# Forming the keys of a context in a scan loop, and its values later, in the cross-attention stage

### What does this kernel compute?

```python
# layer 0: the scan; one step for each token
h = A_bar * h + B_bar * x_t[..., None]
y_t = jnp.sum(C_t[:, None, :] * h, axis=-1)
...
# layer 1: cross-attention
q = (xn @ w_q).reshape(B, SQ, NUM_HEADS, DIM_HEAD)
kv = context @ w_kv                       # (8, 256, 2048)
k, v = jnp.split(kv, 2, axis=-1)
scores = jnp.einsum('bqhd,bkhd->bhqk', q * SCALE, k)
attn = jax.nn.softmax(scores, axis=-1)
out = jnp.einsum('bhqk,bkhd->bqhd', attn, v).reshape(B, SQ, INNER)
out = out @ w_out + b_out
```

### What was edited?

The loop of chunk 0 forms the four key tiles of a batch only, one in every second step, and copies and stores those alone. TensorE's side of this loop is now a hardware loop over the batches, as those of the chunks 1 to 3 are. The value weights (1 MB) are kept in on-chip memory (`w_xv`), and the context of one batch (`cT`, 256 KB) is loaded a batch ahead. The values of the next batch are formed in the cross-attention, four tiles at mid and late of p = 5 and 6, through bank 7, and VectorE copies them into `x_v`; those of batch 0 are formed ahead of the first scores, behind its queries.

```diff
-        X_MID = {3: ("q", 0), 4: ("q", 2)}
-        X_LATE = {2: "xt", 3: ("q", 1), 4: ("q", 3)}
+        X_MID = {3: ("q", 0), 4: ("q", 2), 5: ("v", 0), 6: ("v", 2)}
+        X_LATE = {2: "xt", 3: ("q", 1), 4: ("q", 3), 5: ("v", 1), 6: ("v", 3)}
...
-                sp.dma_start(x_kT[:, slot].rearrange("p (g a) c -> p g (a c)", a=2), both[:, 0:4, :]).then_inc(x_kv[slot], 16)
-                sp.dma_start(x_v[:, slot].rearrange("p h (g c) -> p (h g) c", c=512), both[:, 4:8, :]).then_inc(x_kv[slot], 16)
+                sp.dma_start(x_kT[:, slot].rearrange("p (g a) c -> p g (a c)", a=2), both).then_inc(x_kv[slot], 16)
+
+            def next_context(b):
+                plan_x.wait_full(sp, ("v", 3), b)
+                nxt = b.near(1).index
+                sp.dma_start(cT[:, :, :], ctx_b[:, bass.ds(nxt, 1)].rearrange("p o k c -> p (o k) c")).then_inc(x_ctx, 16)
...
-                        if s == 0:
-                            keep_kv(i, u)
+                        if s == 0 and u % 2:
+                            keep_kv(i, u // 2)
...
+            def x_values(b, m):
+
+                pl.wait_full(dve, ("v", m), b)
+                pl.frees(dve.tensor_copy(x_v[:, b.slot, m // 2, (m % 2) * 512:(m % 2 + 1) * 512], banks[7][:, :]), ("v", m))
+
...
+                        key = {"mid": X_MID, "late": X_LATE}.get(when, {}).get(p)
+                        if key and key[0] == "v":
+                            x_values(nxt, key[1])
...
+            for m in range(4):
+                x_values(b0, m)
             top(b0, 0)
...
-                    pe.wait_ge(kv_taken, 8 * i + g + 1)
-                    bank = cbank[g % 2]
-                    if g < 4:
-                        for a in range(2):
-                            c = (2 * g + a) * P
-                            ins = product(bank[:, a * S:(a + 1) * S],
-                                          [(w_kv[:, k, c:c + P], ctxT[:, k, bass.ds(i * S, S)]) for k in range(KD)])
-                    else:
-                        h, c = (g - 4) // 2, XI + g % 2 * 512
-                        ins = product(bank[:, :], [(ctxT[:, k, bass.ds(i * S + h * P, P)], w_kv[:, k, c:c + 512]) for k in range(KD)])
+                    pe.wait_ge(kv_taken, 4 * i + g + 1)
+                    for a in range(2):
+                        c = (2 * g + a) * P
+                        ins = product(cbank[g % 2][:, a * S:(a + 1) * S],
+                                      [(w_k[:, k, c:c + P], ctxT[:, k, bass.ds(i * S, S)]) for k in range(KD)])
                     ins.then_inc(kv_full, 1)
...
-                        if s == 0 and not (last and u == 7):
-                            kv_group(i + (u + 1) // 8, (u + 1) % 8)
+                        if s == 0 and u % 2 and not (last and u == 7):
+                            kv_group(i + (u + 1) // 8, (u + 1) % 8 // 2)
...
-                    if s == 0:
-                        for b in range(B - 1):
-                            scan_steps(b, False)
-                    else:
-                        with pe.Fori(0, NS // 2 - 1) as i:
-                            scan_steps(i, False)
+                    with pe.Fori(0, NS // 2 - 1) as i:
+                        scan_steps(i, False)
...
+                if key == ("v", 0):
+                    pe.wait_ge(x_ctx, 16 * (b.index + 1))
                 pl.wait_free(pe, key, b)
+                if name == "v":
+                    c, h = (m % 2) * 512, m // 2
+                    ins = product(banks[7][:, :], [(cT[:, k, h * P:(h + 1) * P], w_xv[:, k, c:c + 512]) for k in range(KD)])
+                    pl.fills(ins, key)
+                    return
...
             def weighted_values(b, p):
+                if p == 0:
+                    pl.wait_freed(pe, ("v", 3), b)
...
-            for key in ["xt"] + [("q", m) for m in range(4)]:
+            for key in ["xt"] + [(name, m) for name in "qv" for m in range(4)]:
                 x_project(b0, key)
```

More of the change, by code:

```diff
@@ L214, in build_program @@
         a_parts = [fsb(f"a_part{j}", [P, KD, D], BF16) for j in range(3)]
-        w_kv = work4[:, :, :].rearrange("p (k a) c -> p k (a c)", k=KD)
+        w_k = work4[:, 0:2, :]
         ret = work4[:, 0, :].rearrange("p (k c) -> p k c", k=KD)
@@ L258, in build_program @@
         x_v = sb("x_v", [P, 2, 2, XI])
+        w_xv = sb("w_xv", [P, KD, XI])
+        cT = sb("cT", [P, KD, S])
         w_o2 = sb("w_o2", [P, NP, D])
@@ L398, in build_program @@
         x_kv = [sem(f"x_kv{j}") for j in range(2)]
+        x_ctx = sem("x_ctx")
         x_max = sem("x_max")
@@ L515, in build_program @@
         plan_x = Plan(b_full, b_free, plan_a.end, staged_x(
-            [(key, 0, 7) for key in ["xt"] + [("q", m) for m in range(4)]] + first_scores,
+            [(key, 0, 7) for key in ["xt"] + [("q", m) for m in range(4)] + [("v", m) for m in range(4)]] + first_scores,
             attention_uses({p: [(key, 1, 7)] for p, key in X_MID.items()},
@@ L523, in build_program @@
         W8 = D * F // P // (NS // 2)
-        kv_d = nc.dram_tensor("kv_d", [B, P, 8, 512], F32, kind="Internal").ap()
+        kv_d = nc.dram_tensor("kv_d", [B, P, 4, 512], F32, kind="Internal").ap()
         moved = nc.dram_tensor("moved", [ROOM * P, D + 1], F32, kind="Internal").ap()
@@ L541, in _ @@
             sp.dma_start(ctxT[:, :, :], dr["ctxT"]).then_inc(in_ctx, 16)
-            sp.dma_start(w_kv, dr["w_xkv"]).then_inc(in_ctx, 16)
+            sp.dma_start(w_k, dr["w_xkv"][:, :, 0:XI]).then_inc(in_ctx, 16)
             sp.dma_start(xtk[:, 0], dr["x_tok"][0]).then_inc(in_xtk[0], 16)
@@ L575, in store_kv @@
                         for g in groups:
-                            sp.wait_ge(kv_taken, 8 * i + g + 3)
+                            sp.wait_ge(kv_taken, 4 * i + g + 3)
                             sp.dma_start(kv_d[bass.ds(i, 1), :, g, :].rearrange("o p c -> p (o c)"), kvs[:, g % 4, :])\
@@ L582, in _ @@
                     if s == 0:
-                        store_kv(0, range(4))
+                        store_kv(0, range(2))
                 if s >= 2:
@@ L589, in _ @@
                         if s == 0:
-                            store_kv(i - 1, range(4, 8))
+                            store_kv(i - 1, range(2, 4))
                         load_row(i, 1)
                         if s == 0:
-                            store_kv(i, range(4))
+                            store_kv(i, range(2))
                     if s == 0:
-                        store_kv(B - 1, range(4, 8))
+                        store_kv(B - 1, range(2, 4))
             sp.wait_ge(p_ready, NCH)
@@ L607, in _ @@
             sp.dma_start(w_ent[:, :], dr["w_ent"]).then_inc(in_b2, 16)
+            sp.dma_start(w_xv[:, :, :], dr["w_xkv"][:, :, XI:]).then_inc(in_b2, 16)
+            ctx_b = dr["ctxT"].rearrange("p k (b c) -> p b k c", b=B)
+            sp.dma_start(cT[:, :, :], ctx_b[:, 0]).then_inc(x_ctx, 16)
             sp.dma_start(w_o3[:, :, :], dr["w_o3"]).then_inc(in_b3, 16)
@@ L623, in _ @@
             for j in range(4):
-                sp.wait_ge(kv_stored[j], 16 * (2 * B + 1))
+                sp.wait_ge(kv_stored[j], 16 * (B + 1))
             for j in range(2):
@@ L629, in _ @@
                          .broadcast_to([P, ROOM, D + 1])).then_inc(emptied, 16)
+            next_context(Batch(0))
             next_kv(Batch(0))
             with sp.Fori(0, B // 2 - 2) as j:
-                next_kv(Batch(1, j, True))
-                next_kv(Batch(2, j, True))
+                for d in (1, 2):
+                    next_context(Batch(d, j, True))
+                    next_kv(Batch(d, j, True))
+            next_context(Batch(B - 3))
             next_kv(Batch(B - 3))
+            next_context(Batch(B - 2))
             def tile_weights(i):
@@ L731, in keep_kv @@
                 def keep_kv(i, g):
-                    act.wait_ge(kv_stored[g % 4], 16 * (2 * i + g // 4 + 1))
-                    act.wait_ge(kv_full, 8 * i + g + 1)
+                    act.wait_ge(kv_stored[g], 16 * (i + 1))
+                    act.wait_ge(kv_full, 4 * i + g + 1)
                     act.sem_inc(scan_seen, 1)
@@ L1145, in x2_norm @@
                     for j in range(4):
-                        dve.wait_ge(kv_stored[j], 16 * (2 * B + 1))
+                        dve.wait_ge(kv_stored[j], 16 * (B + 1))
                 for j in range(4):
@@ L1198, in scan_steps @@
                         if s == 0 and not first and u in (3, 6):
-                            dve.wait_ge(kv_full, 8 * i)
+                            dve.wait_ge(kv_full, 4 * i)
                             context_sum(i - 1, u // 6)
@@ L1262, in _ @@
                     if s == 0:
-                        dve.wait_ge(kv_full, 8 * B)
+                        dve.wait_ge(kv_full, 4 * B)
                         for k in range(KD):
@@ L1927, in _ @@
                     if s == 0:
-                        pe.wait_ge(kv_taken, 8 * B + 2)
+                        pe.wait_ge(kv_taken, 4 * B + 2)
```

(4 more changed lines are left out.)

### Where does the old version spend its time?

The page is one execution under the profiler, slowest core; times in us unless marked ns, Lnnn a source line. Parts: engine busy times, 40 slices in busy tenths (PEclk is TensorE's granted clock), DMA queues, the critical chain, the costliest instruction groups (busy, mean ns, idle before and its releaser), DMA issues.

```text
span 2103.7 us, 43710 instructions
## 1 busy us (share of the span) xinstructions
PE 1766.2 (84%) x12807; PEld 1104.3 (52%) x12838; DVE 1547.8 (74%) x4762; ACT 971.2 (46%) x3251; POOL 365.2 (17%) x302
## 2 busy tenths in 40 slices
PE   7999999989998998584656887888698888985995
PEld 3555455545544554462334555555466665654884
DVE  5899599779968995337885677777567676752786
ACT  4666366446644662123552554454355454531231
POOL 1454055315522551000000000000000000020111
PEclk9999999999999999556776898887899999997998
DMA  6554122112211220105800000000011111113320
GB/s 243 154 150 136 42 51 60 31 53 64 63 34 28 62 61 1 70 1 176 170 0 1 1 2 0 1 0 1 0 41 41 41 40 40 41 36 125 109 80 9
DMA packets 55878, 118.75 MB, mean 56 GB/s; under 512 B 9358, under 2 KB 23567, under 8 KB 51024
## 3 DMA queue, kind: packets, MB, share of 16 engines
q1 hardware_dynamic: 53936, 113.19, 17.9%
q0 software_dynamic: 1824, 4.21, 0.6%
HBM read 84.83 MB, written 31.24 MB: 55 GB/s over the span
## 4 chain that ended last, share of the span: by engine, by line
PE 63%; DVE 24%; issue 8%; ACT 4%; DMA 1%; DVEq 1%; SPq 1%; POOL 0%; ACTq 0%; POOLq 0%
PE gbank L1767 21%; PE ybank L1868 11%; PE cbank L1827 8%; PE cbank L1767 6%; PE ybank L1767 4%; PE cbank L2153 2%; PE cbank L2068 2%; PE cbank L1836 2%; DVE x_e L1459 2%; PE cbank L1820 2%; DVE a_e L1459 1%; PE gbank L2084 1%; DVE x_nm L1445 1%; PE ybank L2056 1%; DVE a_nm L1445 1%
## 5 line engine op out<-in xcount | busy, mean ns | idle before, releaser
L1738 POOL TENSOR_TENSOR dbx<-um,bc 128x512 f32<-128x512 f32 x256 | 326.9, 1277 | 469.4 <-DVEq L1124 199.7
L1211 DVE TENSOR_TENSOR_SCAN scan_out<-gbank,dbx 128x260 f32<-128x260 f32 x512 | 326.7, 677 | 7.1 <-DVE ctxT L1157 3.6
L1868 PE MATMUL ybank<-scan_out,ident 128*128 128x512 f32 x512 | 286.1, 641 | 1.9 <-DVE scan_out L1219 1.8
L1827 PEld LDWEIGHTS cbank<-gs,a_part 128*128 128x128 bf16 x5120 | 163.5, 98 | 219.2 <-DVE gs L1192 158.2
L723 ACT ACTIVATE gbank<-ee,a_coef 128x256 f32<-128x256 f32 x512 | 244.0, 476 | 52.2 <-DVE scan_out L1211 30.4
L1827 PE MATMUL cbank<-gs,a_part 128*128 128x8 f16 x5120 | 200.4, 168 | 28.7 <-DVE gs L1192 26.5
L1750 POOL DMA_INDIRECT moved<-x_row,r_desti x16 | 16.0, 997 | 1095.4 <-issue 1068.4
L1219 DVE TENSOR_TENSOR scan_out<-scan_out,bc 128x512 f32<-128x512 f32 x256 | 174.7, 683 | 11.5 <-PE ybank L1868 9.9
L745 ACT ACTIVATE s_cur<-cbank 128x16 f32<-128x16 f32 x256 | 47.1, 184 | 211.7 <-PE cbank L1827 211.7
L883 ACT ACTIVATE x_e<-ybank,x_nm 128x256 f32<-128x256 f32 x256 | 117.9, 484 | 4.1 <-ACT x_xnT L905 2.1
L2153 PE MATMUL cbank<-ident,x_e 128*128 128x128 f32 x512 | 78.2, 302 | 46.3 <-DVE x_e L1459 46.3
(11 more groups left out here) (290 smaller groups left out, 3547.8 us busy)
## 6 DMA issues: line engine op xcount, KB each, us to landing
bc<-bcd SPq DMA_DIRECT2D x64, 512.0 KB, 4.9
kv_d<-x2c SPq DMA_DIRECT2D x64, 256.0 KB, 2.1
w<-in_w SPq DMA_DIRECT2D x11, 1024.0 KB, 4.7
moved<-empty SPq DMA_DIRECT2D x1, 8995.0 KB, 54.4
x_kT<-kv_d SPq DMA_DIRECT2D x8, 1024.0 KB, 5.3
x_v<-kv_d SPq DMA_DIRECT2D x8, 1024.0 KB, 7.3
m_xs<-moved SPq DMA_DIRECT2D x11, 257.0 KB, 3.2
xTc<-in_xT SPq DMA_DIRECT2D x4, 512.0 KB, 4.6
```

Of the source, the lines that this page charges most:

```text
L1211: dve.tensor_tensor_scan(hh[:, u % 2, q].rearrange("p b t -> p (b t)"), abar[h][:, :, :].rearrange("p b t -> p (b t)"), dbx[:, u % 2, q].r ...
L1738: pool.tensor_tensor(dbx[:, u % 2, :, 1:], btc(um[:, u % 4, :]), btc(bc[:, u // 4, 0, :]), ALU.mult).then_inc(drive_done, 1)
L1827: ins = pe.matmul(cbank[u % 2][:, m * B:(m + 1) * B], a_parts[a][:, k, m * P:(m + 1) * P], gs2[:, g, k * B:(k + 1) * B], start=False, stop ...
L1868: pe.matmul(ybank[u % 4][:, :], ident[:, :], hc[:, u % 2, :], start=False, stop=True, skip_group_check=True).then_inc(hc_used, 1)
```

### How fast was the old version?

| | |
|---|---|
| time, median of 3 | 2098.92 us (2097.74 to 2101.0) |
| profiled execution: time, span | 2105.51 us, 2103.7 us |
| TensorE matmul busy | 1766.2 us (84%) |
| VectorE busy | 1547.8 us (74%) |
| ScalarE busy | 971.2 us (46%) |
| GpSimd busy | 365.2 us (17%) |
| chain that ended last | PE 63%, DVE 24%, issue 8%, ACT 4% |
| mean granted TensorE clock | 0.888 of full speed |

### Faster or slower?

New time over old: 1.0259, so slower.

The changed kernel takes 2155.43 us (median; 2150.99 to 2160.38) against 2099.96 us before: a ratio of 1.0259 with a 95% interval of 1.022 to 1.0297, so it is slower, by about 55 us. The profiled execution is the quickest of these, 2150.99 us with a span of 2148.9 us; against the profile before (span 2103.7 us) it shows 45.2 us of the loss. One execution of a later kernel, at 2408.97 us with a mean granted clock of 0.62 where its other nine had 0.88 to 0.89, is left out of that kernel's median.

A forecast was written before the change was run, and what follows sets the result against it. The prediction took VectorE to set the step in chunk 0's loop and TensorE to mostly bound the cross-attention. Its terms, -10 + 51 - 24 + 10.7 = +28 us, gave 2127 us, range 2103 to 2143 us.

The forecast's parts named there:

- The scan loop gives little back: Loop of chunk 0: VectorE's own work sets the step once half the tiles are gone, so only 10 us come off.
- A tile holds TensorE for 1.83 us: Cross-attention: four value tiles for each of seven batches, 28 x 1.83 us, add 51 us.
- The four tiles ahead of the first scores: Head of the cross-attention: batch 0's tiles have nothing beside them, 4 x (1.99 + 0.69) adds 10.7 us.
- 60% of the gaps filled: Cross-attention, pairs 0 and 1: tiles let VectorE catch up, filling about 60% of 5.6 us a batch, 24 us off.
- The strongest way to the other side: Cross-attention: gaps close wholly (39 us), transposes and weighted sums run at full rate (24 us), about 2088 us; faster had chance 0.11.
- A lower clock in the scan loop: Loop of chunk 0: a less busy TensorE is granted a lower clock; a smaller upward risk, no size or own chance given.

### Why was the prediction wrong: right in direction, half of the size?

The main cause: the value tiles cost their full time in the cross-attention, because they stand where TensorE is busy. With the values left out of that stage the kernel took 2092.8 us; with them, at the pairs of heads 5 and 6, 2155.4 us. That is 63 us for the tiles by the medians (60 by the ratios to the kernel before), and with nothing hidden they would be 28 x 1.83 + 10.7 = 62 us. With the same tiles in pairs 7, 0 and 1, where TensorE waits, and their copies on ScalarE, it took 2107.3 us.

- **The scan loop gives little back (forecast 10 us): right, a little too high.** VectorE hardly waited for TensorE in that loop, so its own work set the step once half the tiles were gone; TensorE now waits 28.5 us for it there, and the loop ends 7.9 us sooner. The kernel without values in the cross-attention was 8.0 us quicker than the kernel before by the medians, 5.5 us (1 to 10) by the ratio. So most of the matmuls of the 32 tiles that left the loop had cost nothing there.
- **A tile holds TensorE for 1.83 us (51 us for 28 tiles): right.** In one batch a tile that starts at 1695.85 us is followed by the transposes at 1697.67, 1.82 us later. Seven batches became 49.7 us longer by the trace.
- **The four tiles ahead of the first scores (forecast 10.7 us): right.** They took 10.2 us by the trace. The stretch from the first queries to the first transposes became 12.1 us longer, as one query projection more ran at the lower clock there (3.79 us, where it took 2.01 us before); the sum had no term for that.
- **60% of the gaps filled, 24 us taken off: this is the step that failed.** The gaps are the waits of TensorE for weights that VectorE normalises, and the prediction held that the tiles would let VectorE catch up before them. These waits were 46.3 us before and 48.0 after: nothing was filled. VectorE cannot bank a lead here. It has to take the maxima of a pair out of scores that TensorE forms two pairs ahead, behind the tiles. When the tiles end, VectorE's own work of a pair (3.06 us in one batch, from 1709.07 to 1712.13) is about as long as TensorE's (3.11 us in the kernel before, from the transposes at 1630.64 to those at 1633.75), and behind it comes the layer norm of the next batch: in that batch the transposes of pairs 7, 0 and 1 stand 4.8 and 6.2 us apart. So work that is put ahead of the gap only shifts it.

  What six batches gave back of their tiles' 43.9 us (24 x 1.83) is 3.4 us, and by the traces it came from a higher granted clock (0.96 before, 0.98 after), not from shorter waits. The gaps that the forecast was read from (3.66 and 1.92 us) were also larger than most: in that batch and one other VectorE stood idle for 2.2 to 2.4 us ahead of the layer norm, for nothing that the profile shows, while the same two gaps of three batches without that were 1.1 and about 3.2 us.
- That it was not VectorE's in-order copies that tied it is shown by the kernel in which ScalarE made them at the same places: 2154.6 us, no change. VectorE then waited 75.7 us for scores, where it had waited 56.0 us for tiles and 20.0 for scores. The Trainium skill, page PSUM — Partial Sum Buffer, section Engine vs sequencer instructions, has it that the queues of ScalarE and VectorE are "strict FIFO". The trace agrees, as VectorE stood idle for 2.24 us ahead of a tile's copy with the next pair's work behind it; but that wait was not what the time hung on.
- That the place decides is shown by moving the tiles into pairs 7, 0 and 1: 2124.4 us with VectorE's copies, of which at most 9 us come from three fewer tiles at the head, and 2107.3 us with ScalarE's. The waits for weights fell to 20.5 and 15.3 us.
- **The strongest way to the other side that the prediction named, gaps closed wholly and the transposes behind them back at full rate (2088 us),** needs the tiles in the gaps. There, with ScalarE's copies, it came in part. Six batches gave back 31.8 of the 43.9 us of their tiles: the waits for weights fell from 33.7 to 10.3 us, and at a granted clock of 1.00 instead of 0.96 TensorE was busy about 10.7 us less than its work before and the tiles add up to. Even so the kernel was no quicker than before: ratio 1.003 (1.0001 to 1.0058).
- **A lower clock in the scan loop was named as a small risk.** It came: from 41 to 197 us the granted clock was 1.00 before and 0.95 after. What it cost was not tested, nor where the lead of some 9 us comes from that the trace shows to arise between that loop and the cross-attention.

Summed by the profiled executions: -17.0 us up to the cross-attention, +12.1 in its head, +49.7 in its batches, +0.5 behind them, together about 45 us. The medians differ by 55 us: the profiled execution of the kernel before was 5.5 us above its median, that of the changed kernel 4.4 us below.

### What carries over to other kernels?

In this kernel an idle gap of TensorE was filled by work that its queue held at the gap, not by work one or two pairs ahead of it: ask first whether the engine that makes the gap could use the extra time, and where its next input is formed. Work taken out of a loop in which two engines are level was worth about the wait of the other engine (here 5.5 to 8 us for some 59 us of matmuls, an estimate: 32 tiles at 1.83 us), and it had to be paid in full where it was put back unhidden. When tiles are put into a gap, try their copies on an engine other than the one that makes the gap: that was worth 17 us here, and nothing with the tiles at pairs 5 and 6.

### What did the runs show of the hardware?

TensorE's granted clock fell in the loop of chunk 0 as the engine got idle time there. The windows view of this stretch, before and then after (PE, PEld, DVE, ACT, POOL busy, clock, DMA share, GB/s):

```profile
41.00:197.00 156.00, 156.00 (x492) 93.29 (x491) 140.26 (x210) 100.41 (x305) 79.06 (x63) 1.00 0.49 148
```

```profile
41.00:197.00 156.00, 126.44 (x387) 75.56 (x385) 147.26 (x220) 88.68 (x287) 81.53 (x64) 0.95 0.35 99
```

With the engine busy all of 156 us the granted clock was 1.00 in the mean, with 126 us of them 0.95: part of the stretch ran at the lower of the two levels, and the loop still got shorter, by 7.9 us. TensorE waited 28.5 us for VectorE in it, so it no longer set the step. In the cross-attention the clock went the other way: over six batches it was 0.96 before, 0.98 with the tiles at pairs 5 and 6, and 1.00 with the tiles in the gaps and ScalarE's copies, where TensorE's waits were shortest.
